# Attention steps in batches of two on TensorE, and row scaling six steps behind its statistics

## The edit

TensorE's loop runs over batches of two steps: scores of the first, then whatever else is due (denominators, their spreading, projection work), scores of the second, then the value products of the two steps of the batch before. The projection work of a half row is now cut over batches (6 products each in most pairs) in place of steps (4 each), and denominators, inverses, normalising and the copies of finished groups are placed by batches. The row scaling moves from two steps behind the sum of the second half to seven, with the inverse deviation one or two steps behind that sum and so five or six ahead of the scaling, and it counts on semaphores of its own.

```diff
-                names = (21, 24, 29, 30, 32, 37, 38, 40, 42) if second else (4, 7, 12, 13, 15, 20, 21, 23, 25)
+                names = (21, 24, 30, 30, 32, 38, 38, 39, 44, 45) if second else (4, 6, 12, 12, 14, 20, 20, 22, 27, 28)
...
-        SPLIT, HALF0, HALF0_END, SUM0, HALF1, HALF1_END, SUM1, SCALE_ROW, LARGEST = range(9)
+        SPLIT, HALF0, HALF0_END, SUM0, HALF1, HALF1_END, SUM1, DEVIATION, SCALE_ROW, LARGEST = range(10)
...
-                for place in range(first, last + 1):
-                    fillers.setdefault(place, []).append((q, half, place - first, last - first + 1))
+                for place in range(first // 2, last // 2 + 1):
+                    fillers.setdefault(place, []).append((q, half, place - first // 2, (last - first) // 2 + 1))
...
-                if s in sum1_at:
-                    q = sum1_at[s]
+                if s in deviation_at:
+                    q = deviation_at[s]
                     inverse_deviation(moments[:, q % 2], ln1, q * LN)
                     shift_of(moments[:, q % 2], ln1, q * LN)
...
                 if s in scale_at:
                     q = scale_at[s]
-                    act.wait_ge(ln1, q * LN + LN - 2)
-                    nc.scalar.activation(res[:, q % 2], ..., scale=moments[:, q % 2, 2:3]).then_inc(ln1, 1)
+                    act.wait_ge(ln1, q * LN + LN)
+                    nc.scalar.activation(res[:, q % 2], ..., scale=moments[:, q % 2, 2:3]).then_inc(scaled, 1)
...
-            for s in range(-1, STEPS + SLOTS_OVER):
-                if s + 1 < STEPS:
-                    scores(s + 1)
-                if 1 <= s <= STEPS:
-                    weigh_values(s - 1)
-                if s in group_of_den:
-                    denominators(group_of_den[s])
-                if s - 3 in group_of_den:
-                    spread_out(group_of_den[s - 3])
-                for q, half, part, parts in fillers.get(s, []):
+            def between(u):
+                if u in group_of_den:
+                    denominators(group_of_den[u])
+                if u - 1 in group_of_den:
+                    spread_out(group_of_den[u - 1])
+                for q, half, part, parts in fillers.get(u, []):
                     half_projection(q, half, part, parts)
+
+            for u in range(BATCHES):
+                scores(2 * u)
+                between(u)
+                scores(2 * u + 1)
+                if u >= 1:
+                    weigh_values(2 * u - 2)
+                    weigh_values(2 * u - 1)
+            weigh_values(STEPS - 2)
+            weigh_values(STEPS - 1)
+            for u in range(BATCHES, BATCHES + BATCHES_OVER):
+                between(u)
```

More of the change, by code:

```diff
@@ L66, in build @@
     FIXED = 4 + HG
-    LN = 8
+    LN = 6
     LN2 = 6
@@ L234, in build @@
         ln1 = sem("ln1")
+        scaled = sem("scaled")
+        measured = sem("measured")
         x1_sent = [sem("x1_sent0"), sem("x1_sent1")]
@@ L268, in build @@
         STEPS = len(steps)
-        SLOTS_OVER = 14
+        BATCHES = STEPS // 2
+        BATCHES_OVER = 5
+        SLOTS_OVER = 2 * BATCHES_OVER
         den_at = []
         for n in range(len(groups)):
-            at = begins[n] + lengths[n] + 1
-            den_at.append(max(at, den_at[-1] + 4) if n else at)
+            at = (begins[n] + lengths[n] + 2) // 2
+            den_at.append(max(at, den_at[-1] + 2) if n else at)
         group_of_den = {at: n for n, at in enumerate(den_at)}
-        group_of_end = {begins[n] + lengths[n] - 1: n for n in range(len(groups))}
+        moved_at = {}
+        for n in range(len(groups)):
+            moved_at.setdefault((begins[n] + lengths[n] - 1) // 2 * 2 + 3, []).append(n)
         last_group = {q: n for n, (q, u) in enumerate(groups)}
@@ L284, in places @@
             if p < len(pairs) - 2:
-                names = (21, 24, 29, 30, 32, 37, 38, 40, 42) if second else (4, 7, 12, 13, 15, 20, 21, 23, 25)
+                names = (21, 24, 30, 30, 32, 38, 38, 39, 44, 45) if second else (4, 6, 12, 12, 14, 20, 20, 22, 27, 28)
                 base = (p + 1) * PAIR
             elif p == len(pairs) - 2:
-                names = (17, 20, 23, 24, 26, 29, 30, 32, 33) if second else (4, 7, 10, 11, 13, 16, 17, 19, 20)
+                names = (17, 20, 24, 24, 26, 30, 30, 31, 34, 35) if second else (4, 6, 10, 10, 12, 16, 16, 18, 22, 23)
                 base = (p + 1) * PAIR
             else:
-                names = (39, 40, 40, 41, 40, 40, 41, 42, 43) if second else (30, 33, 34, 35, 36, 37, 38, 39, 40)
+                names = (39, 40, 40, 40, 40, 40, 40, 40, 41, 42) if second else (31, 34, 34, 34, 36, 36, 36, 37, 40, 41)
                 base = p * PAIR
@@ L297, in at_place @@
             return {places(q)[name]: q for q in range(TILES)}
-        SPLIT, HALF0, HALF0_END, SUM0, HALF1, HALF1_END, SUM1, SCALE_ROW, LARGEST = range(9)
-        split_at, sum0_at, sum1_at = at_place(SPLIT), at_place(SUM0), at_place(SUM1)
+        SPLIT, HALF0, HALF0_END, SUM0, HALF1, HALF1_END, SUM1, DEVIATION, SCALE_ROW, LARGEST = range(10)
+        split_at, sum0_at, sum1_at, deviation_at = at_place(SPLIT), at_place(SUM0), at_place(SUM1), at_place(DEVIATION)
         scale_at, largest_at = at_place(SCALE_ROW), at_place(LARGEST)
@@ L462, in _ @@
                         sp.wait_ge(x1_sent[q % 2], 16 * (q // 2))
-                        sp.wait_ge(ln1, (q - 1) * LN)
+                        sp.wait_ge(measured, q - 1)
                     sp.dma_start(res[:, q % 2], x_tiles[tile_row(q)]).then_inc(res_in[q % 2], 16)
@@ L466, in _ @@
                     q = scale_at[s - 1]
-                    sp.wait_ge(ln1, q * LN + LN - 1)
+                    sp.wait_ge(scaled, q + 1)
                     sp.dma_start(x1_d[tile_row(q)], res[:, q % 2]).then_inc(x1_sent[q % 2], 16)
@@ L697, in _ @@
                         nc.scalar.activation(prob[:, s % SLOTS, 2 * p:2 * p + 2], bank[:, 2 * p:2 * p + 2], ACT.Exp, scale=SCALE).then_inc(p_done, 1)
-                if s - 2 in group_of_end:
-                    n = group_of_end[s - 2]
+                for n in moved_at.get(s, []):
                     q = groups[n][0]
@@ L703, in _ @@
                             act.wait_ge(sent, 32 * (TB * G // 2 + 1))
-                    act.wait_ge(pv_done, s - 1 + SLOTS)
+                    act.wait_ge(pv_done, begins[n] + lengths[n] + SLOTS)
                     if q >= TILES_KEPT:
@@ L714, in _ @@
                     q = scale_at[s]
-                    act.wait_ge(ln1, q * LN + LN - 2)
-                    nc.scalar.activation(res[:, q % 2], res[:, q % 2], ACT.Identity, bias=moments[:, q % 2, 3:4], scale=moments[:, q % 2, 2:3]).then_inc(ln1, 1)
+                    act.wait_ge(ln1, q * LN + LN)
+                    nc.scalar.activation(res[:, q % 2], res[:, q % 2], ACT.Identity, bias=moments[:, q % 2, 3:4], scale=moments[:, q % 2, 2:3]).then_inc(scaled, 1)
             act.wait_ge(y_done, 2 * TILES)
@@ L930, in _ @@
                         nc.vector.tensor_tensor(acc[:, n % 2], acc[:, n % 2], new, ALU.add).then_inc(acc_done, 1)
-                if s - 1 in group_of_den:
-                    invert(group_of_den[s - 1])
-                if s - 3 in group_of_den:
-                    normalise_group(group_of_den[s - 3])
+                if s % 2 == 0 and s // 2 in group_of_den:
+                    invert(group_of_den[s // 2])
+                if s % 2 == 0 and s // 2 - 1 in group_of_den:
+                    normalise_group(group_of_den[s // 2 - 1])
                 k, place = divmod(s, PIECE_EVERY)
@@ L949, in _ @@
                     q = largest_at[s]
-                    dve.wait_ge(ln1, q * LN + LN - 1)
-                    nc.vector.tensor_reduce(amax_x[:, q:q + 1], res[:, q % 2], AX.X, ALU.max, apply_absolute_value=True).then_inc(ln1, 1)
-            dve.wait_ge(ln1, LN * TILES)
+                    dve.wait_ge(scaled, q + 1)
+                    nc.vector.tensor_reduce(amax_x[:, q:q + 1], res[:, q % 2], AX.X, ALU.max, apply_absolute_value=True).then_inc(measured, 1)
+            dve.wait_ge(measured, TILES)
             nc.vector.tensor_reduce(small[:, 8:9], amax_x[:], AX.X, ALU.max).then_inc(scale_steps, 1)
@@ L1177, in spread_out @@
                 last.then_inc(spread_done, 1)
-            for s in range(-1, STEPS + SLOTS_OVER):
-                if s + 1 < STEPS:
-                    scores(s + 1)
-                if 1 <= s <= STEPS:
-                    weigh_values(s - 1)
-                if s in group_of_den:
-                    denominators(group_of_den[s])
-                if s - 3 in group_of_den:
-                    spread_out(group_of_den[s - 3])
-                for q, half, part, parts in fillers.get(s, []):
-                    half_projection(q, half, part, parts)
+            def between(u):
[4 more added lines that the diff above has]
+                for q, half, part, parts in fillers.get(u, []):
+                    half_projection(q, half, part, parts)
+            for u in range(BATCHES):
```

(1 more changed line is left out.)

## What the kernel has to compute

```python
# x: (2, 2048, 1024)
q = (x @ wq.T + bq).reshape(b, t, 32, 32)
k1, v1 = x @ wk.T + bk, x @ wv.T + bv            # one head of 32
scores = einsum('bqhd,bkd->bhqk', q, k1) / sqrt(32)
scores = where(causal, scores, -inf)
attn = einsum('bhqk,bkd->bqhd', softmax(scores), v1)
x = layernorm(x + attn.reshape(b, t, 1024) @ wo.T + bo)
x_scale = 448 / max(abs(x)); w_scale = 448 / max(abs(w))
y = clip(x * x_scale, -448, 448) @ clip(w * w_scale, -448, 448) / (x_scale * w_scale)
x = layernorm(x + y)
```

## The kernel as it stood

| what | value |
|---|---|
| time, median of 3 | 2793.57 us |
| profiled execution, time | 2800.54 us |
| profiled execution, span | 2798.8 us |
| mean granted TensorE clock | 0.944 of full |
| TensorE busy | 2545.9 us (91%) |
| VectorE busy | 1731.8 us (62%) |
| ScalarE busy | 1298.5 us (46%) |
| GpSimd busy | 728.2 us (26%) |
| chain that ended last: TensorE | 80% |
| of it scores, values, output projection | 17%, 17%, 15% |
| of it denominators (L1168), their spreading (L1176) | 2%, 2% |

### Profiler output for the unedited kernel

The page is one execution under the profiler, slowest core; times in us unless marked ns, Lnnn a source line. Parts: engine busy times, 40 slices in busy tenths (PEclk is TensorE's granted clock), DMA queues, the critical chain, the costliest instruction groups (busy, mean ns, idle before and its releaser), DMA issues.

```text
span 2798.8 us, 36168 instructions
## 1 busy us (share of the span) xinstructions
PE 2545.9 (91%) x14312; PEld 1553.7 (56%) x14312; DVE 1731.8 (62%) x1293; ACT 1298.5 (46%) x1412; POOL 728.2 (26%) x442
## 2 busy tenths in 40 slices
PE   7999998999999889999989999899999897599998
PEld 5888884344444444444444444444444445488887
DVE  6343438977766666666667767666667764344444
ACT  1222225765665555565655666556656552100000
POOL 2321301221111212121221221212121212466663
PEclk9999998999999999999989999999999999799999
DMA  7343343521221112121121221112121110322221
GB/s 233 114 164 120 114 139 110 125 61 39 50 58 39 39 46 50 39 58 39 39 46 39 50 58 39 40 45 50 39 58 39 39 42 23 128 90 90 90 89 61
DMA packets 150742, 198.01 MB, mean 71 GB/s; under 512 B 8558, under 2 KB 108878, under 8 KB 148558
## 3 DMA queue, kind: packets, MB, share of 16 engines
q1 hardware_dynamic: 126990, 144.71, 19.9%
q10 hardware_dynamic: 23616, 51.39, 4.8%
HBM read 123.72 MB, written 72.35 MB: 70 GB/s over the span
## 4 chain that ended last, share of the span: by engine, by line
PE 80%; DVE 6%; POOL 5%; issue 4%; ACT 2%; DMA 1%; SPq 0%; POOLq 0%; ACTq 0%; DVEq 0%
PE bank L1146 17%; PE bank L1158 17%; PE bank L1131 15%; PE bank L1043 13%; PE bank L1208 13%; POOL moments L521 2%; POOL moments L519 2%; PE bank L1176 2%; ACT prob L697 2%; PE bank L1168 2%; DVE acc L930 2%; DVE stats L751 1%; PE bank L1128 1%; PE bank L1197 1%; DVE res L909 1%
## 5 line engine op out<-in xcount | busy, mean ns | idle before, releaser
L697 ACT ACTIVATE prob<-bank 128x1024 f32<-128x1024 f32 x1088 | 1054.0, 1021 | 554.0 <-PE bank L1146 553.1
L930 DVE TENSOR_TENSOR acc<-acc,prob 128x2048 f32<-128x2048 f32 x420 | 965.0, 2298 | 286.7 <-ACT prob L697 273.8
L1146 PE MATMUL bank<-q_st,keys 98*128 98x512 f32 x2176 | 662.3, 422 | 171.0 <-ACT prob L697 159.4
L1146 PEld LDWEIGHTS bank<-q_st,keys 98*128 98x128 f32 x2176 | 399.5, 196 | 416.5 <-ACT prob L697 325.4
L1158 PE MATMUL bank<-prob,v_t 128*32 128x512 f32 x4352 | 605.1, 629 | 6.6 <-issue 3.4
L568 POOL TENSOR_SCALAR_AFFINE_SELECT prob<-prob 128x1024 f32<-128x1024 f32 x128 | 159.3, 1269 | 996.3 <-ACT prob L697 996.3
L926 DVE TENSOR_TENSOR acc<-prob 128x2048 f32<-128x2048 f32 x60 | 137.5, 2292 | 184.6 <-ACT prob L697 175.8
L1043 PE MATMUL bank<-xt_hi,w_hi 128*128 128x512 f32 x576 | 228.4, 397 | 16.4 <-DVE xt_lo L772 15.7
L1043 PE MATMUL bank<-xt_hi,w_lo 128*128 128x512 f32 x576 | 227.1, 394 | 0.0
L1043 PE MATMUL bank<-xt_lo,w_hi 128*128 128x512 f32 x576 | 226.9, 394 | 0.0
L1131 PE MATMUL bank<-wo_hi,att_lo 128*128 128x512 f32 x512 | 218.6, 427 | 0.0
(11 more groups left out here) (109 smaller groups left out, 2540.8 us busy)
## 6 DMA issues: line engine op xcount, KB each, us to landing
q_st<-q_hi_d SPq DMA_DIRECT2D x128, 256.0 KB
xt_raw<-x_t SPq DMA_DIRECT2D x16, 1024.0 KB, 6.9
q_hi_d<-part_hi ACTq DMA_DIRECT2D x64, 256.0 KB, 2.1
q_lo_d<-part_lo ACTq DMA_DIRECT2D x64, 256.0 KB, 2.3
q_st<-q_lo_d SPq DMA_DIRECT2D x64, 256.0 KB
res<-x SPq DMA_DIRECT2D x32, 512.0 KB, 6.1
x_d<-res SPq DMA_DIRECT2D x32, 512.0 KB, 2.6
x<-x_d SPq DMA_DIRECT2D x32, 512.0 KB, 3.2
```

What stands on the lines that cost most here:

```text
L697: nc.scalar.activation(prob[:, s % SLOTS, 2 * p:2 * p + 2], bank[:, 2 * p:2 * p + 2], ACT.Exp, scale=SCALE).then_inc(p_done, 1)
L930: nc.vector.tensor_tensor(acc[:, n % 2], acc[:, n % 2], new, ALU.add).then_inc(acc_done, 1)
L1146: last = nc.tensor.matmul(bank[:, g].rearrange("p (a n) -> p a n", n=P), keys[:, k // QT, k % QT * P:(k % QT + 1) * P], queries[:, :, g], ...
```

## Timing with the edit

Faster: a run takes 9.7% less time than it did.

The changed kernel takes 2525.53 us (median of 4 runs, 2522.98 to 2527.55) against 2794.97 us before (4 runs), a ratio of 0.9034 with a 95% interval of 0.9015 to 0.9053: 269 us less.

The account below looks back on a forecast made before the run. TensorE was taken to bound the attention stage, held up by the statistics wait and product switches. Sixteen blocks saving 19 us each gave 304, called 315 with a full clock: 2480 us predicted, range 2400 to 2590.

Parts of the forecast that it names:

- The wait: Attention stage: row scaling waits for its statistics, starving TensorE, then half clock; 7 to 9 us a tile, nearly all removed.
- A filled batch of 5.3 us: TensorE, two steps: 1.84 for two scores, 1.38 for six projection products, 1.8 for values, 0.3 for switching.
- a full block of 101 in place of 120: Attention block of 34 steps: seventeen batches 90 us, denominators and their spreading 7, new short waits 4.
- The switching around the value products: TensorE: every change of product kind costs; 0.3 to 0.4 us a round trip, made once for two steps.
- such a wait only in unfilled batches: Second scores wait for the first exponential in unfilled batches, one in 17, which may lose slightly.
- The sum, 315 us: Whole attention stage: sixteen blocks save 16 x 19 = 304 us, somewhat more if the clock stays full, so 315.
- The clock bonus: Addition to the 304 us saved over sixteen blocks if TensorE's clock stays full, bringing the saving to 315.
- The way to the other side: Second scores wait for the exponential, VectorE's sums fall behind; batches 7.3 us, kernel 2830 us; chance of slower 0.03.

## Looking back

### Why the prediction was right, and where it was off

The forecast was 2480 us, from 2400 to 2590; the changed kernel measured 2525.53. Below, a block is 34 steps (two tiles) and a batch two steps; a batch is filled when projection work stands between its two score products.

**The main cause of the 269 us is that ScalarE no longer waits for the row statistics.** With only the scaling moved to about six steps behind its statistics, and every step of TensorE as before, the kernel took 2567.8 us, 230 us less; ScalarE's wait ahead of the 32 scalings fell from 179.4 to 22.5 us and the granted clock in mid-stage rose from 0.91 to 1.00. Each wait had starved TensorE for up to 6.4 us, and after one such wait it ran on at half clock for some 6 us more (granted clock 0.50). With the batches already in, the delay was still worth 165 us (2690.7 to 2525.5), and the batches on top of the delay 42.

**The wait, forecast to cost 7 to 9 us a tile: right.** The delay alone shortened the block of two tiles by 16.2 us, 8.1 a tile.

**A filled batch of 5.3 us and a full block of 101 in place of 120: right.** The trace has 5.36 and 100.8 us.

**The switching around the value products, estimated at 0.3 to 0.4 us for a round trip: nearly.** The forecast began with a cost at every change of product kind; between scores and projection there is none (0.23 us from start to start throughout), only into and out of the values. With neither the values in a row nor the projection work in one piece, a filled batch took 5.63 us, so the round trip that the change saves is worth 0.27 us. (That kernel took 2619.6 us, 20 more than the upper end of what was expected of it, and how those 20 us divide between two waits seen in its trace was not measured.) The Trainium skill, TensorEngine Tiling (Array Packing), section Key Properties, says that a change of tiling mode drains TensorE; the trace agrees with a cost at each such change (the values go through 32 columns of weights, scores and projection through 128).

**What the pair does beside that was not in the forecast.** It also keeps the score products far enough apart. With the value products put one behind each score product and the projection work left in one piece, a batch took 5.89 us and the kernel 2626 us, 58 us slower than with the delay alone, because score products 2.0 us apart outrun the exponential. With the pair kept but only half of the projection work between the scores, a batch took 6.06 us. In the changed order the second scores start 2.4 us behind the first and the next ones 2.9 us behind the second, and in a filled batch of mid-stage neither waits by more than 0.05 us. The prediction expected such a wait only in unfilled batches; that held, but by this balance.

**The sum, 315 us: the step that failed.** It multiplied the 19 us of a full block by all sixteen blocks and added 11 us for the clock. Fifteen blocks did save 18.8 us each, 282 us in all (from the 35th step's first exponential to the end of the last one: 1798.6 us before, 1516.6 after). The first block, which has no earlier tile to project or scale, got longer by 8.2 us, 85.2 to 93.4, where the sum had 19 saved. A batch without projection work takes 5.35 us there, as long as a filled one, because its second scores wait for its first exponential; with one value product behind each score product two such steps take 4.50. Every kernel with the two value products in a row took 93 to 94 us for this block, every other one 85 to 86. The prediction had named this wait, but as a slight loss in one batch of 17, and the sum gave it nothing. The clock bonus was counted twice, since the half-clock time was already in the 7 to 9 us a tile and the block of 101 was added up from products at full clock. Short by 27, by 3 and by 11 us, that is the 41 us between the 315 forecast and the 274 that the attention stage lost.

**The way to the other side did not come.** VectorE was to fall behind on its sums and stretch the batches; it is busy for 101 of 120 us in mid-stage, and ScalarE's exponentials waited 2.5 us for it in the whole kernel.

**The two parts are not additive.** The batches alone saved 107 us, on top of the delay 42. With the batches alone the wait was still there but cost less, 11.2 us a block in place of 16.2: in one place ScalarE waited 4.52 us, not 5.99, and TensorE, with two value products queued, starved for 4.1 us, not 6.4. The forecast was made for both together and is untouched by this, but whoever reads the worth of one part must say with or without the other.

### What to carry to other kernels

An engine that waits in its program order for a small chain elsewhere stops everything it does after that: before reordering the busiest engine, look for short dependent chains whose consumer sits ahead of critical work, and move the consumer some steps later. When work is regrouped to save switches, check how far apart it leaves the instructions that another engine must serve in between; filler belongs in the gap that is too short, and where there is no filler the new order can be slower than the old. And a saving per block is to be multiplied by the blocks that have the work, with those that have none priced apart.

### What the runs showed of the hardware

A GpSimd instruction on 128 numbers took 2.07 us beside VectorE's sums of two SBUF tensors (29 times of 29) and 0.21 to 0.23 us without them, and in the place shown it ended 0.1 us behind the sum. A value product (32 columns of weights, float32) cost 1.00 us alone among others of 128 columns and 0.93 us as one of two in a row, and the first product behind it 0.34 us in place of 0.23. Products of 128 columns of weights followed each other 0.23 us apart whether they were scores or projection. A wait of TensorE of 6.4 us was followed by half clock (granted clock 0.50), projection products 0.43 us apart, until about 6 us after the restart.
